# Set-up phases and magnitudes on ScalarE with constant scales, and every step ahead of the layer stack placed singly, batch by batch

### What is the reference?

```python
x = x + tanh(g_xattn[0]) * L0_xattn(layernorm(x), ctx)   # top-32 cross attention, FiLM, S4D convolution, FiLM, gelu MLP
x = x + tanh(g_ffn[0])   * L0_ffn(layernorm(x))          # 8 experts, the best 2 weighted
x = x + tanh(g_xattn[1]) * L1_xattn(layernorm(x), ctx)   # 16-head cross attention
x = x + tanh(g_ffn[1])   * L1_ffn(layernorm(x))          # 6 layers of local attention and gated MLP

# the S4D convolution in L0_xattn; D = 128 channels, 64 states, L = 128 steps
dt = exp(log_dt); A = A_re + 1j * A_im; C = C_re + 1j * C_im
dtA = dt[:, None] * A
dC = C * (exp(dtA) - 1.0) / A
powers = exp(dtA[:, :, None] * arange(L))                # here l = 16 i + j, i < 8, j < 16
K = 2.0 * einsum('dn,dnl->dl', dC, powers).real
y = irfft(rfft(x, n=2 * L) * rfft(K, n=2 * L))[:L] + x * D_skip
```

### What was edited?

The arguments of the tables leave GpSimd and VectorE: ScalarE makes each of the 16 (or 8) columns by one operation with a constant scale, with the bias or the exponential in the same operation. `x0` and `conv` lose their pipelines and become one function for each step and sequence; the convolution runs for one sequence at a time, in another bank of PSUM. All orders up to the stack are rewritten; `v0`, `place`, `film`, `Fc` and `Fs` are loaded on a semaphore of their own. The stack itself stays as it is.

```diff
@@ GpSimd
-            pool.tensor_tensor(sT1, over(turns, NJ), along(w0("j"), NJ), ALU.mult)...        # wave_j_turns
-            pool.tensor_tensor(sQc, over(dta_re, NI), along(w0("i"), NI), ALU.mult)...       # arg_i
-            pool.tensor_tensor(sT1, sT1, co("off").unsqueeze(2).to_broadcast([128, 128, NJ]), ALU.add)...
-            pool.tensor_tensor(sP, over(dta_re, NJ), along(w0("j"), NJ), ALU.mult)...        # arg_j
...
+            x0_root(0)
+            x0_root(1)
+            wave_turned()
+            row_sines()
+            x0_film_root(0)
...
@@ ScalarE
-            act.wait_ge(SG.sem, SG.at("arg_i", 0))
-            act.activation(sQc, sQc, ACT.Exp).then_inc(SA.sem, SA.step("mag_i"))
...
-            act.wait_ge(SG.sem, SG.at("arg_j", 0))
-            act.activation(sP, sP, ACT.Exp).then_inc(SA.sem, SA.step("mag_j"))
+            def wave_phases():
+                act.wait_ge(SV.sem, SV.at("turns", 0))
+                for j in range(NJ):
+                    ins = act.activation(sT1[:, :, j], turns, ACT.Identity, bias=co("off"), scale=float(j))
+            def row_phases():
+                for i in range(NI):
+                    ins = act.activation(sQ2[:, :, i], turns, ACT.Identity, bias=co("quarter"), scale=float(NJ * i))
+                for i in range(NI):
+                    ins = act.mul(sQ[:, :, i], turns, float(NJ * i))
+            def row_magnitudes():
+                for i in range(NI):
+                    ins = act.activation(sQc[:, :, i], dta_re, ACT.Exp, scale=float(NJ * i))
+            def wave_magnitudes():
+                for j in range(NJ):
+                    ins = act.activation(sP[:, :, j], dta_re, ACT.Exp, scale=float(j))
...
+            step_sizes()
+            magnitude()
+            wave_phases()
+            row_phases()
+            row_magnitudes()
+            wave_magnitudes()
+            step_phases_turned()
+            x0_turned_out(0)
...
@@ VectorE
-            tt("sin_i_turns", sQ, over(turns, NI), along(w0("i"), NI), ALU.mult)
-            ts("cos_i_turns", sQ2, sQ, 0.25, None, ALU.add)
...
+            step_phases()
+            masks()
+            x0_in(0)
+            wave_whole()
+            step_turns()
+            row_turns()
+            x0_centre(0)
+            inverse_of_a()
+            x0_keys_spread(0)
+            numerators()
+            input_factors()
+            row_factors()
+            x0_in(1)
+            row_cosines()
+            x0_top(0, 0)
+            x0_centre(1)
+            x0_top(0, 1)
+            wave_powers()
+            x0_top(0, 2)
+            rows_summed()
+            x0_top(0, 3)
...
+            kernel_transformed_out()
+            x0_filmed(0)
+            bands()
+            conv(0)
+            f0_in(0)
+            f0_centre(0)
+            x0_weights(1)
...
+            x0_filmed(1)
+            f0_down_in(0)
+            f0_down_centre(0)
+            conv(1)
+            f0_out(0)
+            route_in(0)
...
@@ TensorE
-                    pe.matmul(pA[:, 0, 0:GB * D], w0("Fc"), uc, start=True, stop=True)
-                    pe.matmul(pA[:, 1, 0:GB * D], w0("Fs"), uc, start=True, stop=True)
+            def conv_forward(b):
+                pe.wait_ge(V1d.sem, V1d.at("u", b))
+                pe.matmul(pC[:, 1, 0:D], w0("Fc"), U[:, b, :], start=True, stop=True)
+                pe.matmul(pC[:, 1, D:2 * D], w0("Fs"), U[:, b, :], start=True, stop=True)
```

More of the change, by code:

```diff
@@ L311, in flamingo @@
         cy, cx, cx2 = (part(D, at=f0 + 1152 + 128 * i) for i in range(3))
+        cm, cz, co2, cg, cb = (part(D, at=2048 + 128 * i) for i in range(5))
+        cyb = part(2 * D, at=2688)
         ACC = XD
@@ new lines, in _, with x0_root, x0_film_root, x0_film_affine @@
+            pool.wait_ge(s_zero, 4)
+            def x0_root(b):
+                root(pool, V1a, N1a, b, N1, half[:])
+            def x0_film_root(b):
+                root(pool, V1d, G1d, b, N2, half[:])
+            def x0_film_affine(b):
+                pool.wait_ge(V1d.sem, V1d.at("xn", b))
+                pool.wait_ge(G1d.sem, G1d.at("b", b - 1))
+                pool.wait_ge(ld_rows, 16)
+                pool.tensor_tensor(ag[:], a2[:], r0("g_in"), ALU.mult).then_inc(G1d.sem, G1d.step("g"))
+                pool.wait_ge(G1d.sem, G1d.at("g", b))
+                pool.wait_ge(V1d.sem, V1d.at("u1", b - 1))
+                pool.tensor_tensor(ay[:], ag[:], r0("b_in"), ALU.add).then_inc(G1d.sem, G1d.step("b"))
@@ new lines, in x0_film_out, with over @@
+            def x0_film_out(b):
+                pool.wait_ge(V1d.sem, V1d.at("fb", b))
+                pool.wait_ge(V1d.sem, V1d.at("u", b - 1))
+                mod = r0("mod").to_broadcast([T, 2 * D])
+                pool.tensor_tensor(fm[:], fb[:, 0:2 * D], mod, ALU.mult).then_inc(G1d.sem, G1d.step("fm"))
+                pool.tensor_tensor(FO[:, b, :], fb[:, 2 * D:4 * D], mod, ALU.mult).then_inc(G1d.sem, G1d.step("fo"))
+            def over(x, m):
+                return x.unsqueeze(2).to_broadcast([128, 128, m])
@@ new lines, in wave_turned, with row_sines @@
+            def wave_turned():
+                pool.wait_ge(SV.sem, SV.at("wave_j_whole", 0))
+                pool.tensor_tensor(sT1, sT1, sT2, ALU.subtract).then_inc(SG.sem, SG.step("wave_j_frac"))
+            def row_sines():
+                pool.wait_ge(SA.sem, SA.at("sin_i_sin", 0))
+                pool.wait_ge(SV.sem, SV.at("row_sin", 0))
+                pool.tensor_tensor(sQ, sQ, sQc, ALU.mult).then_inc(SG.sem, SG.step("sin_i_mag"))
+                pool.wait_ge(SG.sem, SG.at("sin_i_mag", 0))
+                pool.tensor_tensor(sQ3, sQ, over(num_im, NI), ALU.mult).then_inc(SG.sem, SG.step("row_i_sin"))
@@ new lines, in x0_turned, with x0_keys @@
+            def x0_turned(b):
+                pe.wait_ge(ld_first, 16 * N_FIRST)
+                pe.wait_ge(V1a.sem, V1a.at("xn", b))
+                pe.wait_ge(A1b.sem, A1b.at("xT_out", b - 1))
+                pe.transpose(pA[:, 0, 0:T], XD[:, b, :], ident[:]).then_inc(P1b.sem, P1b.step("xT"))
+            def x0_keys(b):
+                pe.wait_ge(ld_first, 16 * N_FIRST)
+                pe.wait_ge(V1b.sem, V1b.at("kbd", b - 1))
+                pe.matmul(pB[:, 0, 0:S2], w0("k0", k=DC), CX[0:DC, b, :], start=True, stop=True).then_inc(P1b.sem, P1b.step("k"))
@@ new lines, in x0_queries, with x0_scores @@
+            def x0_queries(b):
+                pe.wait_ge(A1b.sem, A1b.at("xT_out", b))
+                pe.wait_ge(A1b.sem, A1b.at("Q_out", b - 1))
+                pe.matmul(pA[:, 1, 0:T], w0("Wq"), axT, start=True, stop=True).then_inc(P1b.sem, P1b.step("Q"))
+            def x0_scores(b):
+                pe.wait_ge(SV.sem, SV.at("context_mask", 0))
+                pe.wait_ge(V1c.sem, V1c.at("sub", b - 1))
+                pe.wait_ge(A1c.sem, A1c.at("work", b - 1))
+                pe.matmul(pB[:, 1, 0:H0 * S2], ones[:], vm[:, b, :].unsqueeze(1).to_broadcast([1, H0, S2]), start=True, stop=False)
+                pe.wait_ge(A1b.sem, A1b.at("Q_out", b))
+                pe.wait_ge(V1b.sem, V1b.at("kbd", b))
+                pe.matmul(pB[:, 1, 0:H0 * S2], aqT, akb.rearrange("p h s -> p (h s)"), start=False, stop=True).then_inc(P1b.sem, P1b.step("S"))
@@ new lines, in x0_values, with x0_values_film @@
+            def x0_values(b):
+                pe.wait_ge(ld_first, 16 * N_FIRST)
+                pe.wait_ge(ld_film, 16)
+                pe.wait_ge(A1v.sem, A1v.at("vT_out", b - 1))
+                pe.matmul(pD[:, 1, 0:S2], w0("v0", k=DC), CX[0:DC, b, :], start=True, stop=True).then_inc(P1v.sem, P1v.step("vT"))
+            def x0_values_film(b):
+                pe.wait_ge(A1v.sem, A1v.at("vT_out", b))
+                pe.wait_ge(A1v.sem, A1v.at("vf_out", b - 1))
+                pe.matmul(pD[0:S2, 0, :], avT[b], w0("film"), start=True, stop=True).then_inc(P1v.sem, P1v.step("vf"))
@@ new lines, in x0_mean_turned, with x0_film @@
+            def x0_mean_turned(b):
+                pe.wait_ge(V1c.sem, V1c.at("mean", b))
+                pe.wait_ge(A1v.sem, A1v.at("vf_out", B - 1))
+                pe.wait_ge(A1d.sem, A1d.at("aT_out", b - 1))
+                pe.transpose(pD[0:S2, 1, 128:256], at_, ident[:]).then_inc(P1d.sem, P1d.step("aT"))
+            def x0_film(b):
+                pe.wait_ge(A1d.sem, A1d.at("aT_out", b))
+                pe.wait_ge(V1d.sem, V1d.at("fb", b - 1))
+                pe.matmul(pD[:, 0, :], aT[0:S2, :], avf[b][0:S2, :], start=True, stop=True).then_inc(P1d.sem, P1d.step("film"))
@@ new lines, in kernel_rows, with kernel_placed @@
+            def kernel_rows():
+                pe.wait_ge(SV.sem, SV.at("row_i", 0))
+                for d in range(128):
+                    ins = pe.matmul(pC[0:NJ, d // 64, (d % 64) * NI:(d % 64) * NI + NI], sP[:, d, :], sQc[:, d, :], start=True, stop=True)
+                ins.then_inc(SP.sem, SP.step("rows"))
+            def kernel_placed():
+                pe.wait_ge(ld_film, 16)
```

(192 more changed lines are left out.)

663 lines of the change are left out of this document (250 added, 413 removed).

### What does the profiler show before the change?

The page is one execution under the profiler, slowest core; times in us unless marked ns, Lnnn a source line. Parts: engine busy times, 40 slices in busy tenths (PEclk is TensorE's granted clock), DMA queues, the critical chain, the costliest instruction groups (busy, mean ns, idle before and its releaser), DMA issues.

```text
span 503.0 us, 10155 instructions; the slowest of 8 cores (498.7 to 503.0 us)
## 1 busy us (share of the span) xinstructions
PE 361.8 (72%) x3684; PEld 287.0 (57%) x3696; DVE 314.4 (63%) x790; ACT 268.4 (53%) x756; POOL 192.1 (38%) x195
## 2 busy tenths in 40 slices
PE   0300185547897867798989898989898989898774
PEld 0100172236896545666767676767676767676653
DVE  1889888534435385647676767676757575767512
ACT  1130511022866141748585858585849494959572
POOL 0724401252430232463635454454536161616130
PEclk9999999756999697799999999999999999999956
DMA  7992000000000500000032003200410050000000
GB/s 150 308 332 111 0 3 1 0 1 2 1 1 1 214 1 2 1 1 1 2 101 115 2 3 122 96 2 1 160 57 2 1 209 9 1 1 2 2 1 10
DMA packets 4021, 25.54 MB, mean 51 GB/s; under 512 B 923, under 2 KB 2180, under 8 KB 2820
## 3 DMA queue, kind: packets, MB, share of 16 engines
q1 hardware_dynamic: 3972, 24.89, 15.1%
HBM read 24.76 MB, written 0.13 MB: 49 GB/s over the span
## 4 chain that ended last, share of the span: by engine, by line
PE 42%; DVE 20%; issue 15%; POOL 11%; ACT 9%; DMA 1%; SPq 1%; POOLq 0%; DVEq 0%; ACTq 0%
PE pA L946 4%; ACT arena L1225 4%; POOL arena L638 4%; PE pD L1044 4%; PE pC L992 4%; PE pD L1037 4%; DVE arena L1469 3%; POOL arena L633 3%; PE pC L1001 2%; PE pD L922 2%; PE pC L1010 2%; DVE mx L1532 2%; DVE tables L1577 2%; PE pD L929 2%; DVE arena L1577 1%
## 5 line engine op out<-in xcount | busy, mean ns | idle before, releaser
L638 POOL TENSOR_TENSOR arena<-arena,rsum 128x512 f32<-128x512 f32 x48 | 49.5, 1042 | 84.5 <-DVE rsum L1548 84.3
L633 POOL TENSOR_TENSOR arena<-arena 128x512 f32<-128x512 f32 x48 | 61.0, 1273 | 26.4 <-DVE arena L1469 26.4
L985 PE MATMUL pC<-xsT,WL 128*128 128x128 f32 x384 | 52.7, 286 | 18.9 <-DVE arena L1469 14.2
L1469 DVE TENSOR_TENSOR arena<-pC,tables 128x1024 f32<-128x1024 f32 x48 | 56.7, 1219 | 7.7 <-ACT arena L1218 7.1
L985 PEld LDWEIGHTS pC<-xsT,WL 128*128 128x128 f32 x384 | 46.5, 194 | 25.8 <-issue 22.1
L1225 ACT ACTIVATE arena<-pA,nm,rq 128x128 f32<-128x128 f32 x96 | 43.0, 474 | 2.4 <-DVE nm L1536 2.4
L1225 ACT ACTIVATE arena<-pB,nm,rq 128x128 f32<-128x128 f32 x96 | 43.3, 492 | 0.0
L899 PE MATMUL pC<-arena 128*16 128x8 f32 x256 | 7.0, 174 | 43.1 <-DVE arena L1574 43.1
L1532 DVE TENSOR_REDUCE mx<-pA 128x4 f32<-128x512 f32 x24 | 16.5, 687 | 25.3 <-PE pB L946 25.3
L899 PEld LDWEIGHTS pC<-arena 128*16 128x16 f32 x256 | 6.9, 103 | 44.0 <-DVE arena L1574 44.0
L1218 ACT ACTIVATE arena<-pC 128x512 f32<-128x512 f32 x48 | 26.9, 620 | 3.9 <-PE pC L985 3.9
(11 more groups left out here) (325 smaller groups left out, 974.9 us busy)
## 6 DMA issues: line engine op xcount, KB each, us to landing
WL<-w_l SPq DMA_DIRECT2D x6, 2624.0 KB, 11.9
arena<-mw SPq DMA_DIRECT2D x1, 2048.0 KB, 18.7
WL<-mw SPq DMA_DIRECT2D x1, 2048.0 KB, 22.5
W<-w SPq DMA_DIRECT2D x1, 1540.0 KB
R<-r SPq DMA_DIRECT2D x1, 840.0 KB, 11.2
rope_sb<-rope SPq DMA_DIRECT2D x1, 384.0 KB
B<-l_b SPq DMA_DIRECT2D x1, 384.0 KB
W<-w SPq DMA_DIRECT2D x1, 268.0 KB, 3.7
```

Of the source, the lines that this page charges most:

```text
L633: pool.tensor_tensor(r[:, 4 * x + 1 + half, :], r[:, 4 * x + 1 + half, :], r[:, 4 * x + 3 * (1 - half), :], ALU.add).then_inc(done[f"{name ...
L638: pool.tensor_tensor(prob[:, 4 * g:4 * g + 4, :], prob[:, 4 * g:4 * g + 4, :], rsum[:, in_group(g)].unsqueeze(2).to_broadcast([T, 4, T]), ...
L985: ins = pe.matmul(bank[name][:, 128 * c:128 * c + 128], weight(n, W_QKV + x * INNER + 512 * half + 128 * c, 128), xsT[:], start=True, stop ...
L1469: dve.tensor_tensor(out_, src, tab, ALU.mult).then_inc(done[f"{name}m{b}"], 1)
```

### How long did it take before?

| what | value |
| --- | --- |
| time, median of 3 | 505.39 us (503.91 to 505.74) |
| the profiled execution: its time | 504.92 us |
| its span, slowest core (core 4) | 503.0 us; other cores 498.7 to 501.8 |
| busy share of TensorE, VectorE, ScalarE, GpSimd | 72%, 63%, 53%, 38% |

### Faster or slower?

The edit saved 6.0% of the run time.

The changed kernel took 474.38 us in the median (472.69 to 477.14), the kernel before 505.39 us on the same chip (503.91 to 505.74): a ratio of 0.940, interval 0.933 to 0.946. A fourth run of the kernel before took 538.1 us, in the slower state that some executions fall into whatever the kernel, and is left out. The change makes that 31 us less, where 25 were forecast. The profiled core spans 473.5 us, the median core 469.2 us, against 500.7 us for the median core before.

What follows compares the result with a forecast made beforehand. Up to the first kernel rows the prediction took VectorE's order, held up by GpSimd, as the bound. Earlier rows and sequence 0 running ahead left about 25 us at the stack: 505.4 - 25 = 480 us, between 471 and 491.

Steps and rivals of the forecast that it cites:

- VectorE held up by GpSimd in the set-up: Before the first kernel rows: two-operand GpSimd work stretches VectorE's centring to 3.68 us and two scalar operations to 7.25 us.
- 48 ScalarE columns in 10 to 15 us: Set-up: 48 small added ScalarE operations at 0.21 to 0.31 us each, beginning near 8.5 us.
- VectorE's numerators behind them near 24 us: Set-up: VectorE's numerators wait for the sines behind the added ScalarE operations, near 24 us.
- the matrix products of the kernel rows at 46 us: End of the set-up: the product of the rows starts at 46 us, 14 us earlier than before.
- the way to a slower kernel, 1.0 us a column: Set-up: strided ScalarE columns cost four times the price, some 35 us ahead of the numerators, leaving 515 us; slower 0.02.
- Convolution of sequence 0 near 77 us: Behind the rows: sequence 0 no longer waits for sequence 1; its convolution ends near 77 us, where both ended at 103.25.
- first expert near 97 us: After interleaving sequence 1's work into sequence 0's MLP: the first expert starts near 97 us rather than at 122.00 us.
- second cross attention's norm near 119 us: After the experts' start: the second cross attention's first norm comes near 119 us rather than at 145.22 us.
- The gain that reaches the stack is about 25 us, since the stack itself is unchanged: Last step of the sum: about 25 us of gain reaches the unchanged stack, so 505.4 - 25 = 480 us.

### Why was the forecast right in direction and mechanism, and 6 us short?

**What the gain is made of.** The kernel became 31 us faster (ratio 0.940), and three orders share it. The largest is the set-up, in which the 56 ScalarE columns replace the tables' arguments that GpSimd and VectorE made: the columns with their order on VectorE, put into the kernel before with nothing else changed, took 13.6 us off its time (490.65 against 504.23 us), and taking them out of the changed kernel cost 16.6 us. Its cause in the main is that GpSimd no longer holds VectorE up there: three small scalar operations and a copy that took 12.8 us before took 1.05 us once GpSimd's four argument operations were moved away. The second is the lead of sequence 0 over sequence 1: with its convolution put back behind sequence 1's FiLM the changed kernel lost 5.6 us (480.01 us). The third is the order from the last experts to the first units of the stack: put back, it cost 7.0 us (481.33 us), a part of it through TensorE's clock. Together 26 of the 31 us; the other 5 were not isolated: what is left is the rest of the interleaving ahead of the experts, which no run undid by itself, and what the parts are worth only jointly.

**VectorE held up by GpSimd in the set-up: right, and shown.** The forecast read three small operations, one of 3.68 us and two of 7.25 us together, as GpSimd's doing. With the same four argument operations moved from GpSimd to VectorE, and nothing else, VectorE had 8.2 us more work and the kernel before became 4.0 us faster (501.43 us, ratio 0.992). The Trainium skill, in "SBUF — State Buffer", section "Who interferes with whom", describes such a hold-up: GpSimd and VectorE share a pair of ports as an exclusive lock, kept for a whole instruction; scalar operations and copies on VectorE can take it, and a VectorE operation with two inputs in SBUF meets GpSimd's reads there. The traces agree: in the kernel before with the ScalarE columns put in, two scalar operations of 128 columns took 4.71 us beside a GpSimd operation of 4.58 us that began 0.05 us after them, and with the arguments on VectorE 0.48 us with GpSimd idle.

**48 ScalarE columns in 10 to 15 us, VectorE's numerators behind them near 24 us, the matrix products of the kernel rows at 46 us: right, though the columns were miscounted.** They are 56 operations of 128 columns, from start to start 0.22 us (exponentials) to 0.29 us (phases with a bias column) each, 14.5 us in all; at the forecast's own price of 0.21 to 0.31 us they come to 12 to 17 us. That 48 gave the right length is luck: the count was too low and the upper end of its price a little too high. The numerators, VectorE's first products that need the step's sine and cosine, began at 24.69 us and the matrix products at 46.7 us. Writing with a stride cost ScalarE little: the way to a slower kernel, 1.0 us a column, did not come.

**Convolution of sequence 0 near 77 us, first expert near 97 us, second cross attention's norm near 119 us: right.** Measured 75.8, 95.1 and 119.5 us (medians of the cores). That this lead is worth something at the end was the open point, and the 5.6 us lost with the later convolution of sequence 0 settle it: 5.2 us at the first expert, 5.4 us at the end of the last.

**"The gain that reaches the stack is about 25 us, since the stack itself is unchanged": this step was 6 us short.** The stack's pace is unchanged, 281.4 us from its first attended output to the end in both kernels. But the sum stopped at the second cross attention's first norm and took the 50 us from there to the stack as fixed, though the diff reorders them on all engines. The gain was 24.6 us when sequence 1's norm began, 29.1 us at the stack's first maxima and 31.5 us at its first attended output. With only those orders put back, the distance from sequence 1's norm to the first maxima grew from 30.9 to 35.1 us, and from there to the first attended output from 16.2 to 18.5 us (medians over the cores). So these orders are worth the difference, but partly through the clock granted to TensorE. One core that had the old order and kept its clock (1.00 from 140 to 145 us, where the other seven were granted 0.50 to 0.68) needed 31.9 us for the first of the two distances, the others 34.7 to 37.7. At an equal granted clock (0.89 over the first distance, 0.90 over the second) the order saved about 1 us in each; the rest came only on cores with a lower clock. Why the clock fell on seven cores and not on the eighth stays open. Two steps of the order are visible. VectorE now copies sequence 0's transposed probabilities before the last expert's sum, so that the centring of sequence 1 no longer stands behind that copy: it comes 1.7 us after its statistics, with the old order 3.8 us, or 2.7 us on the core that kept its clock. And half of sequence 0's transposes run ahead of the last expert (1.04 us for eight, at the higher clock level), where with the old order all stand behind it (the first eight 1.99 us at the lower level, 1.10 us on the core that kept the higher).

### What carries over to other kernels?

When a small operation takes ten times its price, look at what the neighbouring engine does at that moment and whether both end together; moving that work even onto the held-up engine itself can win (4.0 us here), and moving it to an idle third engine wins more (13.6 us, with the order around it). A chain of milestones (first product, first expert, first unit) priced one by one gave a forecast right within 2 us at each; the error sat in the one stretch of the diff that was not priced. Letting one batch run ahead can be worth most of its lead at the end: 7.1 us later for one convolution made the kernel 5.6 us slower. And before a loss is put down to an order, look at the granted clock core by core: here one core with the same order and a higher clock lost much less.

### What did the runs show of the hardware beyond what was expected?

- ScalarE operations of 128 columns that write every 16th or 8th element took 0.40 to 0.45 us each (exponential or multiplication with a constant scale) and 0.48 to 0.51 us (phase with a bias column), but overlap: from start to start they cost 0.22 to 0.24 and 0.29 us. A dense exponential had taken 0.31 us, 0.21 us from its start to that of the next operation.
- GpSimd is held up too. Its power of one column took 0.55 us alone, but 1.40 and 1.46 us while VectorE ran a scalar operation of 2,048 columns or a product of 1,024. The second, from the changed kernel's timeline:

```profile
32.21 1.22 DVE L1711 TENSOR_TENSOR arena<-arena 128x1024 f32<-128x1024 f32 x1
...
32.37 1.46 POOL L169 TENSOR_TENSOR N<-N,minus_half 128x1 f32<-128x1 f32 x1 [17.31 <-DVE N L162]
```
